# Plain fp32 scores in all four pairs of an attention and feed-forward kernel

## The chip, the core and the metric

The kernel runs on one core of a Trainium2 chip. The metric is device time in microseconds (us) from one launch: 270.18 us is the median of three runs of the kernel before (269.47 to 270.26). One further execution was profiled; it took 270.1 us, of which 268.3 us lie between its first and its last instruction (the span), so 1.8 us lie around the span.

## The reference, cut to what matters

One layer over 1024 rows of width 256: linear causal attention with 16 query heads in 4 groups (4 key and value heads, head width 128), then a feed-forward block with ternary weights, each followed by a residual and a layer norm.

```python
q = (x @ Wq.T); k = (x @ Wk.T); v = (x @ Wv.T)      # 16, 4 and 4 heads of 128
q = q * cos + rotate_half(q) * sin                  # k the same
qf = elu(q) + 1.0
kf = elu(k) + 1.0
# for each row s: state += k_s v_s^T ; z += k_s
# out_s = (q_s . state) / (q_s . z + EPS)
x = layernorm(x + out @ Wo.T)
h1 = x @ w1q.T; h3 = x @ w3q.T                      # w1q, w3q, w2q ternary
x = layernorm(x + (silu(h1) * h3) @ w2q.T)
```

The kernel computes the scan in chunks of 128 rows. Inside a chunk it multiplies the features of the keys and the queries (the scores), masks them causally and multiplies them with the values; what earlier chunks left comes in through the state.

## The kernel before, in words

The 1024 rows are cut into four pairs of two chunks (pair 0 to 3, chunk c = 0 or 1 in each). There are 32 slots, n = 0 to 31: slot n belongs to pair n // 8, head group g = n % 8 // 2 and chunk c = n % 2; j below is n % 8. Each engine runs a program written out by hand: its function `slot(n)` is called for n = 0 to 31, with code before and after for the start and the end. Semaphores join the engines.

TensorE (PE) does this in a slot, in this order: `scores(n)`; `items(n)`, a piece of the projections of the next pair (in pair 3 pieces of the feed-forward block instead); `out_project(n - 2)`; in some slots a turn of keys or of rows; `turn_attn(n - 1)`; `attend(n)`. The line numbers of these in the profile: scores L506 and L523, projections L442 (q and k) and L472 (v), output projection L576, turn of the attended rows L561, attend L542, L544 and L548, feed-forward L611, L618, L637, L644.

Most products that need more than the reduced fp32 (fp32r) are made from halves: an operand a is stored as hi = a rounded to fp32r by ScalarE (ACT) and lo = a - hi, by VectorE (DVE) or GpSimd (POOL), and three fp32r matmuls lo·hi, hi·hi and hi·lo are accumulated. Others are one plain fp32 matmul in the program; the profile shows such a one as two MATMUL records.

The scores are done in both ways. In pair 0 `plain_scores` (L506) multiplies the unsplit features: one plain fp32 matmul of 128 x 512 for the four heads of a group. In pairs 1 to 3 `scores` (L523) takes three fp32r matmuls of 128 x 512 from q_hi, q_lo, kt_hi and kt_lo. For them ACT runs `q_high(n + 1)` in slots 7 to 30 and `k_high` once for each of pairs 1 to 3, and POOL runs `q_low(n + 1)` (L1517) and `k_low` (L1522) behind them.

The features come from a chain for each unit of projection (5 in a pair, k and four groups of q): PE projects; ACT swaps the halves (`swap_halves`, the by_sin copies of L771); POOL multiplies by sine (`times_sin`, L1512); DVE multiplies by cosine (`times_cos`, L1040) and adds (`rotated`, L1047); ACT takes the exponential (`exps`, L821); DVE finishes (`feature`, L1058). The features of the keys of pairs 1 to 3 lie in one buffer, kft; those of pair 0 in a part of x_all. The attended rows take PE's turn (L561), ACT's at_hi (L771), DVE's at_lo (L1133) and PE's output projection (L576).

Of the kernel before, what the change touches and what calls it, by code (L numbers as in the profile page):

```python
# [7 lines left out]
P = 128  # L8
# [41 lines left out]
def build(nc, x_seq, x_t, wk_t, w_in, wo_t, w1_t, w3_t, w13_t, w2_t, w2_rest, masks, tables, out):  # L50
    with ExitStack() as ctx:
# [29 lines left out]
        kft = sb("kft", [P, GROUPS, PT])  # L81
        q_hi = [sb(f"q_hi{i}", [P, REP, P], F32R) for i in range(2)]
        q_lo = [sb(f"q_lo{i}", [P, REP, P], F32R) for i in range(2)]
        kt_hi = [sb(f"kt_hi{i}", [P, GROUPS, PT], F32R) for i in range(2)]
        kt_lo = [sb(f"kt_lo{i}", [P, GROUPS, PT], F32R) for i in range(2)]
# [8 lines left out]
        at_lo = sb("at_lo", [P, GW], F32R)  # L94
        x1t_hi = sb("x1t_hi", [P, KT, S], F32R)
# [18 lines left out]
        kft_first = x_all[:, CHUNKS // 2:, :]  # L114

# [51 lines left out]
        def attn_parts(n):  # L167

            if n == SLOTS - 1:
                return [a[0][:, :, :].rearrange("p h q -> p (h q)") for a in (q_hi, q_lo)]  # L170
            return at_hi[:, :], at_lo[:, :]
# [41 lines left out]
        a_qh = sem("q_high_split")  # L213
        a_kh = sem("kt_high_split")
# [53 lines left out]
        g_ql = sem("q_low_split")  # L268
        g_kl = sem("kt_low_split")
# [137 lines left out]
        def _(pe):  # L407
# [68 lines left out]
            def turn_k(chunk, dst):  # L476
# [14 lines left out]
                for g in range(GROUPS):  # L491
                    k = kft if pair else kft_first
                    last = nc.tensor.transpose(dst[:, g * P:(g + 1) * P], k_cols(k, g, c), ident)  # L493
                last.then_inc(p_kn, 1)

            def plain_scores(n):
                _, g, c = pgc(n)
# [5 lines left out]
                else:  # L503
                    pe.wait_ge(v_qf, unit(0, g + 1) + 1)
                    pe.wait_ge(v_pr, n)
                nc.tensor.matmul(score_ps.rearrange("p (h q) -> p h q", h=REP), k_cols(kft_first, g, c),  # L506
                                 qf[g % 2][:, :, chunk_of(c)], start=True, stop=True).then_inc(p_sc, 1)

            def scores(n):
                pair, g, c = pgc(n)  # L510
                if pair == 0:
                    plain_scores(n)
                    return
                pe.wait_ge(a_qh, n - 7)
                pe.wait_ge(g_ql, n - 7)
                if g == 0 and c == 0:
                    pe.wait_ge(a_kh, pair)
                    pe.wait_ge(g_kl, pair)
                pe.wait_ge(v_pr, n)
# [249 lines left out]
        def _(act):  # L769
# [53 lines left out]
            def q_high(n):  # L823
                pair, g, c = pgc(n)
                act.wait_ge(v_qf, unit(pair, g + 1) + 1)
                if n >= 10:
                    act.wait_ge(p_sc, n - 1)
# [820 lines left out]
```

## Time and profile before

| what | value |
|---|---|
| median of three runs | 270.18 us (269.47 to 270.26) |
| profiled execution | 270.1 us, span 268.3 us |
| PE busy | 259.8 us, 97% of the span |
| DVE busy | 212.5 us, 79% |
| ACT busy | 146.8 us, 55% |
| POOL busy | 131.9 us, 49% |
| granted TensorE clock, mean | 0.996 of full |

Busy time is the sum over an engine's records; matmuls are pipelined, and the end of a record is modelled, so the time that one matmul takes from TensorE is read from start to start, or from the chain of waits, and not from its own duration. The share of time that an engine sat idle before an instruction counts only where PE waits for that instruction in the end.

### The profile page before, as it was taken

The numbers are of one execution on the slowest core, as the hardware profiler recorded it, in microseconds if no ns is written. First come the engines' busy times: TensorE is split into PE (matmuls) and PEld (weight loads), VectorE is DVE, ScalarE is ACT, GpSimd is POOL, SyncE is SP. The second block draws the span as 40 slices with busy tenths as digits, with TensorE's granted clock in tenths as the row PEclk, the third lists the DMA queues.
The fourth block names the chain that finished last, engine by engine and source line by source line (L and its number), as shares of the span: only waits on it lengthen the run. The fifth ranks groups of instructions, "written<-read, shape, count | busy, mean of one in ns | idle before, by whom it ended". The sixth has DMA issues, their size and how long they took to land.

```text
span 268.3 us, 5266 instructions
## 1 busy us (share of the span) xinstructions
PE 259.8 (97%) x2010; PEld 245.3 (91%) x2010; DVE 212.5 (79%) x392; ACT 146.8 (55%) x216; POOL 131.9 (49%) x89
## 2 busy tenths in 40 slices
PE   8999989999999999999999999999999999999992
PEld 8968869988899999999999999999999999999981
DVE  2785999996985979978959699899978859557565
ACT  4595967627473855473735355637274464434751
POOL 1697486724762444529435355184754316213452
PEclk9999999999999999999999999999999999999998
DMA  7946101260300010000000000000000000100102
GB/s 238 412 151 238 39 4 39 87 244 1 120 0 2 0 42 1 2 0 0 2 0 2 1 2 0 5 0 0 2 0 2 0 2 0 43 0 0 42 1 78
DMA packets 5796, 12.10 MB, mean 45 GB/s; under 512 B 546, under 2 KB 2572, under 8 KB 5772
## 3 DMA queue, kind: packets, MB, share of 16 engines
q1 hardware_dynamic: 5628, 11.64, 12.2%
q8 instruction: 16, 0.26, 0.4%
q10 hardware_dynamic: 144, 0.13, 0.1%
q14 instruction: 8, 0.07, 0.1%
HBM read 10.73 MB, written 1.05 MB: 44 GB/s over the span
## 4 chain that ended last, share of the span: by engine, by line
PE 73%; DVE 4%; issue 1%; ACT 1%; POOL 1%; POOLq 0%; ACTq 0%; DVEq 0%
PE ps L576 15%; PE ps L442 13%; PE ps L542 9%; PE ps L544 9%; PE ps L618 6%; PE ps L523 6%; PE ps L561 4%; PE ps L644 3%; PE ps L472 3%; PE ps L548 2%; DVE qf L1058 1%; DVE by_cos L1040 1%; POOL w_hi L1545 1%; PE ps L493 1%; PE ps L586 1%
## 5 line engine op out<-in xcount | busy, mean ns | idle before, releaser
L1512 POOL TENSOR_TENSOR by_sin<-by_sin,cos_sin 128x1024 f32<-128x1024 f32 x18 | 44.0, 2446 | 49.5 <-ACT by_sin L771 49.5
L771 ACT ACTIVATE by_sin<-ps 64x1024 f32<-64x1024 f32 (+1 forms) x40 | 39.1, 978 | 30.2 <-PE ps L442 29.5
L1517 POOL TENSOR_TENSOR q_lo<-qf,q_hi 128x512 fp32r<-128x512 f32 x24 | 35.3, 1469 | 29.9 <-ACT q_hi L771 29.8
L544 PE MATMUL ps<-state,qf 128*128 128x129 f32 x224 | 43.3, 275 | 0.0
L442 PE MATMUL ps<-xc_lo,w_hi 128*128 128x256 f32 x144 | 42.8, 298 | 0.2 <-DVE by_cos L1040 0.2
L442 PE MATMUL ps<-xc_hi,w_lo 128*128 128x256 f32 x144 | 40.7, 282 | 0.0
L442 PE MATMUL ps<-xc_hi,w_hi 128*128 128x256 f32 x144 | 40.6, 282 | 0.0
L576 PE MATMUL ps<-wo_hi,at_lo 128*128 128x256 f32 x124 | 35.2, 284 | 0.6 <-DVE at_lo L1133 0.6
L1040 DVE TENSOR_TENSOR by_cos<-ps,cos_sin 128x1024 f32<-128x1024 f32 x18 | 22.0, 1223 | 17.2 <-ACT by_sin L771 17.1
L576 PE MATMUL ps<-wo_lo,at_hi 128*128 128x256 f32 x124 | 35.0, 282 | 0.0
L576 PE MATMUL ps<-wo_hi,at_hi 128*128 128x256 f32 x124 | 34.8, 281 | 0.0
L544 PEld LDWEIGHTS ps<-state,qf 128*128 128x128 f32 x224 | 34.0, 192 | 0.0
L1545 POOL TENSOR_TENSOR w_hi<-by_cos,w_hi 128x256 fp32r<-128x256 f32 x20 | 14.6, 740 | 34.1 <-ACT w_hi L771 34.1
L442 PEld LDWEIGHTS ps<-xc_lo,w_hi 128*128 128x128 f32 x144 | 27.3, 190 | 3.8 <-issue 3.1
L442 PEld LDWEIGHTS ps<-xc_hi,w_hi 128*128 128x128 f32 x144 | 27.3, 190 | 1.9 <-issue 1.1
L771 ACT ACTIVATE at_hi<-ps 128x512 fp32r<-128x512 f32 x31 | 18.4, 593 | 17.8 <-PE ps L561 17.5
L821 ACT ACTIVATE qf<-by_cos,neg_one 128x1024 f32<-128x1024 f32 x15 | 17.3, 1152 | 19.2 <-PE ps L548 14.2
L442 PEld LDWEIGHTS ps<-xc_hi,w_lo 128*128 128x128 f32 x144 | 27.4, 190 | 0.0
L1133 DVE TENSOR_TENSOR at_lo<-ps,at_hi 128x512 fp32r<-128x512 f32 x31 | 21.2, 682 | 6.4 <-ACT at_hi L771 6.4
L1047 DVE SCALAR_TENSOR_TENSOR by_cos<-by_cos,by_sin 128x1024 f32<-128x1024 f32 x18 | 24.5, 1363 | 1.8 <-POOL by_sin L1512 1.8
L542 PE MATMUL ps<-raw,probs 128*128 128x129 f32 x128 | 24.8, 275 | 0.0
L576 PEld LDWEIGHTS ps<-wo_hi,at_lo 128*128 128x128 f32 x124 | 23.4, 188 | 0.9 <-DVE at_lo L1133 0.8
(156 smaller groups left out, 670.4 us busy)
## 6 DMA issues: line engine op xcount, KB each, us to landing
raw_ffn<-wo_t SPq DMA_DIRECT2D x4, 512.0 KB, 4.2
raw_ffn<-w_t SPq DMA_DIRECT2D x3, 640.0 KB, 4.8
raw_ffn<-w_in SPq DMA_DIRECT2D x3, 512.0 KB, 8.4
xt<-x_t SPq DMA_DIRECT2D x4, 256.0 KB, 3.4
cos_sin<-tables SPq DMA_DIRECT2D x4, 256.0 KB, 3.2
raw<-w_in SPq DMA_DIRECT2D x2, 512.0 KB, 7.0
x_all<-x_seq SPq DMA_DIRECT2D x2, 512.0 KB, 4.1
out<-x_all SPq DMA_DIRECT2D x7, 128.0 KB, 1.7
```

The lines of the kernel that those rows point to most:

```text
L442: last = nc.tensor.matmul(dst[:, h, :], wp[:, k, h * P:(h + 1) * P], xp[:, k, :], start=(k == 0 and m == 0), stop=(k == KT - 1 and m == 2))
L542: last = nc.tensor.matmul(o, probs[:, h * P:(h + 1) * P], values, start=True, stop=chunk == 0)
L544: last = nc.tensor.matmul(o, qf[(GROUPS * pair + g) % 2][:, h, c * P:(c + 1) * P], state[:, g, 0:VW], start=False, stop=True)
L576: last = nc.tensor.matmul(y_ps[:, c, :], ap[:, h * P:(h + 1) * P], wp[:, hh, :], start=(hh == 0 and m == 0 and c == 0), stop=(hh == HEADS ...
L771: return nc.scalar.activation(out_ap, in_ap, ACT.Copy)
L821: nc.scalar.activation(dst, by_cos[u % 2][:, :, :], ACT.Exp, bias=neg_one[:, :]).then_inc(a_ex, 1)
L1040: nc.vector.tensor_tensor(by_cos[u % 2][:, :, :], unit_ps(u), table(pair, 0), ALU.mult).then_inc(v_cos, 1)
L1047: nc.vector.scalar_tensor_tensor(by_cos[u % 2][:, :, :].rearrange(flat), by_cos[u % 2][:, :, :].rearrange(flat), 1.0, by_sin[u % 2][:, :, ...
L1133: nc.vector.tensor_tensor(lo, at_ps, hi.bitcast(F32), ALU.subtract).then_inc(v_al, 1)
L1512: nc.gpsimd.tensor_tensor(by_sin[u % 2][:, :, :], by_sin[u % 2][:, :, :], sin, ALU.mult).then_inc(g_sin, 1)
L1517: nc.gpsimd.tensor_tensor(q_lo[n % 2][:, :, :], qf[(GROUPS * pair + g) % 2][:, :, c * P:(c + 1) * P], q_hi[n % 2][:, :, :].bitcast(F32), A ...
L1545: nc.gpsimd.tensor_tensor(g_lo[i % HC][0:n, :], gate[i % 2][0:n, :], g_hi[i % HC][0:n, :].bitcast(F32), ALU.subtract).then_inc(f_gl, 1)
```

## The change

All scores are now made by one function, `scores`, with one plain fp32 matmul of the unsplit features kft and qf. The halves q_hi, q_lo, kt_hi and kt_lo, the functions `q_high`, `k_high`, `q_low` and `k_low` with their calls, and four semaphores are gone. The features of the keys get two buffers, kft0 and kft1, used by pairs in turn (pair 0 keeps its place in x_all). ACT's `exps` of a key unit waits in pair 3 alone, for the scores and the turns of pair 1, where it waited in pairs 2 and 3 for `k_low`. The last slot's attended rows had borrowed q_hi and q_lo; they get buffers of their own.

```diff
@@ -78,11 +78,7 @@
         by_cos = [sb(f"by_cos{i}", [P, REP, PT]) for i in range(2)]
         by_sin = [sb(f"by_sin{i}", [P, REP, PT]) for i in range(2)]
         qf = [sb(f"qf{i}", [P, REP, PT]) for i in range(2)]
-        kft = sb("kft", [P, GROUPS, PT])
-        q_hi = [sb(f"q_hi{i}", [P, REP, P], F32R) for i in range(2)]
-        q_lo = [sb(f"q_lo{i}", [P, REP, P], F32R) for i in range(2)]
-        kt_hi = [sb(f"kt_hi{i}", [P, GROUPS, PT], F32R) for i in range(2)]
-        kt_lo = [sb(f"kt_lo{i}", [P, GROUPS, PT], F32R) for i in range(2)]
+        kft_of = [sb(f"kft{i}", [P, GROUPS, PT]) for i in range(2)]
         kn_even = sb("kn", [P, 2, GW])
         v1_even = sb("v1", [P, 2, GROUPS, VS])
         state = sb("state", [P, GROUPS, VS])
@@ -92,6 +88,7 @@
         attn = sb("attn", [P, GW])
         at_hi = sb("at_hi", [P, GW], F32R)
         at_lo = sb("at_lo", [P, GW], F32R)
+        last_at = [sb(f"last_at{i}", [P, GW], F32R) for i in range(2)]
         x1t_hi = sb("x1t_hi", [P, KT, S], F32R)
         x1t_lo = sb("x1t_lo", [P, KT, S], F32R)
         unread = x1t_hi[:, :, :].rearrange("p k s -> p (k s)")
@@ -113,6 +110,10 @@
 
         kft_first = x_all[:, CHUNKS // 2:, :]
 
+        def kft(pair):
+            return kft_of[pair % 2] if pair else kft_first
+
+
         v1_odd = raw[:, 0:2 * GROUPS * VS].rearrange("p (c g d) -> p c g d", c=2, g=GROUPS)
         res_at = 2 * GROUPS * VS
         res = raw[:, res_at:res_at + 2 * DM].rearrange("p (c d) -> p c d", c=2)
@@ -167,7 +168,7 @@
         def attn_parts(n):
 
             if n == SLOTS - 1:
-                return [a[0][:, :, :].rearrange("p h q -> p (h q)") for a in (q_hi, q_lo)]
+                return [a[:, :] for a in last_at]
             return at_hi[:, :], at_lo[:, :]
 
         H_BANK = [0, 1] * HC + [0, 1, 4, 5, 0, 1, 6, 4, 5, 0, 1, 6]
@@ -489,39 +486,22 @@
                 else:
                     pe.wait_ge(a_v, 2 * pair + 1)
                 for g in range(GROUPS):
-                    k = kft if pair else kft_first
-                    last = nc.tensor.transpose(dst[:, g * P:(g + 1) * P], k_cols(k, g, c), ident)
+                    last = nc.tensor.transpose(dst[:, g * P:(g + 1) * P], k_cols(kft(pair), g, c), ident)
                 last.then_inc(p_kn, 1)
 
-            def plain_scores(n):
-                _, g, c = pgc(n)
+            def scores(n):
+                pair, g, c = pgc(n)
                 if n == 0:
                     pe.wait_ge(v_qf0[0], 1)
                     pe.wait_ge(v_qf0[1], 1)
 
                     pe.wait_ge(a_v, 2)
                 else:
-                    pe.wait_ge(v_qf, unit(0, g + 1) + 1)
+                    pe.wait_ge(v_qf, unit(pair, g + 1) + 1)
                     pe.wait_ge(v_pr, n)
-                nc.tensor.matmul(score_ps.rearrange("p (h q) -> p h q", h=REP), k_cols(kft_first, g, c),
-                                 qf[g % 2][:, :, chunk_of(c)], start=True, stop=True).then_inc(p_sc, 1)
-
-            def scores(n):
-                pair, g, c = pgc(n)
-                if pair == 0:
-                    plain_scores(n)
-                    return
-                pe.wait_ge(a_qh, n - 7)
-                pe.wait_ge(g_ql, n - 7)
-                if g == 0 and c == 0:
-                    pe.wait_ge(a_kh, pair)
-                    pe.wait_ge(g_kl, pair)
-                pe.wait_ge(v_pr, n)
-                qh, ql = [a[n % 2][:, :, :].rearrange("p h q -> p (h q)") for a in (q_hi, q_lo)]
-                kh, kl = k_cols(kt_hi[pair % 2], g, c), k_cols(kt_lo[pair % 2], g, c)
-                for m, (kp, qp) in enumerate([(kl, qh), (kh, qh), (kh, ql)]):
-                    last = nc.tensor.matmul(score_ps, kp, qp, start=(m == 0), stop=(m == 2))
-                last.then_inc(p_sc, 1)
+                nc.tensor.matmul(score_ps.rearrange("p (h q) -> p h q", h=REP), k_cols(kft(pair), g, c),
+                                 qf[(GROUPS * pair + g) % 2][:, :, chunk_of(c)],
+                                 start=True, stop=True).then_inc(p_sc, 1)
 
             def attend(n):
                 pair, g, c = pgc(n)
@@ -809,30 +789,16 @@
                 pair, r = divmod(u, UNITS)
                 act.wait_ge(v_ro, u + 1)
                 if r == 0:
-                    if pair >= 2:
-                        act.wait_ge(a_kn, 2 * pair)
-                        act.wait_ge(g_kl, pair - 1)
-                    dst = kft[:, :, :]
+                    if pair >= 3:
+                        act.wait_ge(a_kn, 2 * pair - 2)
+                        act.wait_ge(p_sc, 8 * (pair - 1))
+                    dst = kft(pair)[:, :, :]
                 else:
                     m = GROUPS * pair + r - 1
                     if m >= 2:
                         act.wait_ge(p_o, 2 * m - 2)
                     dst = qf[m % 2][:, :, :]
                 nc.scalar.activation(dst, by_cos[u % 2][:, :, :], ACT.Exp, bias=neg_one[:, :]).then_inc(a_ex, 1)
-
-            def q_high(n):
-                pair, g, c = pgc(n)
-                act.wait_ge(v_qf, unit(pair, g + 1) + 1)
-                if n >= 10:
-                    act.wait_ge(p_sc, n - 1)
-                src = qf[(GROUPS * pair + g) % 2][:, :, c * P:(c + 1) * P]
-                copy(q_hi[n % 2][:, :, :], src).then_inc(a_qh, 1)
-
-            def k_high(pair):
-                act.wait_ge(v_qf, unit(pair, 0) + 1)
-                if pair >= 2:
-                    act.wait_ge(p_sc, 8 * (pair - 1))
-                copy(kt_hi[pair % 2][:, :, :], kft[:, :, :]).then_inc(a_kh, 1)
 
             def copy_k(chunk, src):
                 pair, c = divmod(chunk, 2)
@@ -920,10 +886,6 @@
                     exps(nxt)
                 if j == 6 and more:
                     exps(nxt + 1)
-                    if pair:
-                        k_high(pair + 1)
-                if 7 <= n < SLOTS - 1:
-                    q_high(n + 1)
                 if j == 0:
                     swap_halves(unit(pair, 3))
                 if j == 0 and pair:
@@ -948,8 +910,6 @@
                     swap_halves(nxt + 2)
                 if n == 1:
                     split_weight(6)
-                if n == 6:
-                    k_high(1)
                 if n == 10:
                     sum_weights()
                 if j == 4 and pair == PAIRS - 1:
@@ -1052,7 +1012,7 @@
             def feature(u):
 
                 pair, r = divmod(u, UNITS)
-                dst = qf[(GROUPS * pair + r - 1) % 2] if r else kft
+                dst = qf[(GROUPS * pair + r - 1) % 2] if r else kft(pair)
                 dve.wait_ge(a_ex, u + 1)
                 flat = "p h t -> p (h t)"
                 nc.vector.scalar_tensor_tensor(dst[:, :, :].rearrange(flat), dst[:, :, :].rearrange(flat), 1.0,
@@ -1511,17 +1471,6 @@
                 sin = cs[pair % 2][:, 1, :].unsqueeze(1).to_broadcast([P, REP, PT])
                 nc.gpsimd.tensor_tensor(by_sin[u % 2][:, :, :], by_sin[u % 2][:, :, :], sin, ALU.mult).then_inc(g_sin, 1)
 
-            def q_low(n):
-                pair, g, c = pgc(n)
-                pool.wait_ge(a_qh, n - 7)
-                nc.gpsimd.tensor_tensor(q_lo[n % 2][:, :, :], qf[(GROUPS * pair + g) % 2][:, :, c * P:(c + 1) * P],
-                                        q_hi[n % 2][:, :, :].bitcast(F32), ALU.subtract).then_inc(g_ql, 1)
-
-            def k_low(pair):
-                pool.wait_ge(a_kh, pair)
-                nc.gpsimd.tensor_tensor(kt_lo[pair % 2][:, :, :], kft[:, :, :],
-                                        kt_hi[pair % 2][:, :, :].bitcast(F32), ALU.subtract).then_inc(g_kl, 1)
-
             def power(pair):
                 pool.wait_ge(v_ve, pair + 1)
                 nc.gpsimd.tensor_tensor(rstd[:, :], veps[:, :], neg_half[:, :], ALU.pow).then_inc(g_rs, 1)
@@ -1551,8 +1500,6 @@
                 more = pair + 1 < PAIRS
                 if j == 3 and pair:
                     power(pair - 1)
-                if 7 <= n < SLOTS - 1:
-                    q_low(n + 1)
                 if (n == 1) if pair == 0 else (j == 0):
                     times_sin(unit(pair, 3))
                 if n == 2:
@@ -1573,8 +1520,6 @@
                     wait_split(pool, K)
                     wait_split(pool, Q0)
                     nc.gpsimd.memset(v1_odd[:, :, :, HD:VS], 1.0).then_inc(g_set, 1)
-                if j == 6 and more:
-                    k_low(pair + 1)
                 if not more and j >= 2:
                     i = 2 * (j - 2)
                     gate_low(i)
```

On PE, at the start of slot 8 (the first score of pair 1), before. The column after the operation names what is written and read; L442 is the projection that follows.

```order
L548 MATMUL ps<-v,kn 128x129
L523 MATMUL ps<-q_hi,kt_lo 128x512
L523 MATMUL ps<-q_hi,kt_hi 128x512
L523 MATMUL ps<-q_lo,kt_hi 128x512
L442 MATMUL ps<-xc_lo,w_hi 128x256
```

And now:

```order
L528 MATMUL ps<-v,kn 128x129
L502 MATMUL ps<-qf,kft 128x512
L439 MATMUL ps<-xc_lo,w_hi 128x256
L439 MATMUL ps<-xc_hi,w_hi 128x256
L439 MATMUL ps<-xc_hi,w_lo 128x256
```

Three instructions became one; what stands before and behind is the same.

On ACT from slot 6 to the start of slot 8, before (by_sin is a swap of halves for the unit of slot 6, raw is the turned keys of pair 1, xc_hi the half of the next x, at_hi belongs to the attended rows, qf is the exponential of slot 8):

```order
L771 ACTIVATE by_sin<-ps 64x1024 x2
L771 ACTIVATE kt_hi<-kft 128x1024
L771 ACTIVATE raw<-ps 128x512
L771 ACTIVATE at_hi<-ps 128x512
L771 ACTIVATE q_hi<-qf 128x512
L771 ACTIVATE raw<-ps 128x512
L771 ACTIVATE xc_hi<-xt 128x512
L771 ACTIVATE at_hi<-ps 128x512
L821 ACTIVATE qf<-by_cos,neg_one 128x1024
```

And now:

```order
L751 ACTIVATE by_sin<-ps 64x1024 x2
L751 ACTIVATE raw<-ps 128x512
L751 ACTIVATE at_hi<-ps 128x512
L751 ACTIVATE raw<-ps 128x512
L751 ACTIVATE xc_hi<-xt 128x512
L751 ACTIVATE at_hi<-ps 128x512
L801 ACTIVATE qf<-by_cos,neg_one 128x1024
```

kt_hi and q_hi are gone, and the rest keeps its order; kt_hi stood behind the swap by_sin and not ahead of it.

On POOL from slot 4 to slot 11, before (by_sin is `times_sin`, rstd the power of the layer norm):

```order
L1512 TENSOR_TENSOR by_sin<-by_sin,cos_sin 128x1024 x2
L1522 TENSOR_TENSOR kt_lo<-kft,kt_hi 128x1024
L1517 TENSOR_TENSOR q_lo<-qf,q_hi 128x512 x2
L1512 TENSOR_TENSOR by_sin<-by_sin,cos_sin 128x1024
L1517 TENSOR_TENSOR q_lo<-qf,q_hi 128x512
L1512 TENSOR_TENSOR by_sin<-by_sin,cos_sin 128x1024
L1517 TENSOR_TENSOR q_lo<-qf,q_hi 128x512
L1527 TENSOR_TENSOR rstd<-veps,neg_half 128x2
```

And now, from slot 4 into pair 3:

```order
L1472 TENSOR_TENSOR by_sin<-by_sin,cos_sin 128x1024 x4
L1476 TENSOR_TENSOR rstd<-veps,neg_half 128x2
L1472 TENSOR_TENSOR by_sin<-by_sin,cos_sin 128x1024 x5
L1476 TENSOR_TENSOR rstd<-veps,neg_half 128x2
L1472 TENSOR_TENSOR by_sin<-by_sin,cos_sin 128x1024 x5
```

Only the sines and the small power of the layer norm are left; a sine no longer stands behind a q_lo or a kt_lo.

## Rows read from the trace of the kernel before

**Rows 1.** The page: span; engine shares; granted clock in 40 slices (tenths).
```profile
span 268.3 us, 5266 instructions
PE 259.8 (97%) x2010; PEld 245.3 (91%) x2010; DVE 212.5 (79%) x392; ACT 146.8 (55%) x216; POOL 131.9 (49%) x89
...
PEclk9999999999999999999999999999999999999998
```

**Rows 2.** The page: the chain of waits by line, shares of the span.
```profile
PE ps L576 15%; PE ps L442 13%; PE ps L542 9%; PE ps L544 9%; PE ps L618 6%; PE ps L523 6%; PE ps L561 4%; PE ps L644 3%; PE ps L472 3%; PE ps L548 2%; DVE qf L1058 1%; DVE by_cos L1040 1%; POOL w_hi L1545 1%; PE ps L493 1%; PE ps L586 1%
```

**Rows 3.** Windows: from:to, length, busy of PE, PEld, DVE, ACT, POOL, clock, DMA.
```profile
66.00:72.70 6.70, 6.13 (x51) 5.69 (x50) 6.09 (x9) 2.58 (x5) 6.37 (x3) 1.00 0.36 120
72.70:240.00 167.30, 167.30 (x1346) 162.74 (x1345) 138.06 (x255) 89.44 (x132) 77.24 (x51) 1.00 0.01 4
240.00:268.30 28.30, 22.82 (x175) 20.87 (x173) 17.70 (x52) 12.38 (x29) 10.66 (x15) 0.96 0.09 29
```

**Rows 4.** The chain in order of time: start, length, engine, tile, line, instructions.
```profile
59.91 0.86 PE ps L506 x2
60.77 1.44 PE ps L442 x12
...
73.06 0.70 PE ps L523 x3
...
80.47 0.69 PE ps L523 x3
81.15 2.88 PE ps L442 x24
```

**Rows 5.** Windows on PE from L548's start to L442's second start: length, busy, clock.
```profile
72.68:73.72 1.04, 1.04 (x8) 1.00 0.00 0
59.53:60.73 1.20, 1.20 (x8) 1.00 0.07 26
```

**Rows 6.** Groups of score matmuls: count, busy us, mean ns of one, idle before.
```profile
L523 PE MATMUL ps<-q_hi,kt_lo 128*128 128x512 f32 x24 | 11.4, 476 | 0.0
L523 PE MATMUL ps<-q_lo,kt_hi 128*128 128x512 f32 x24 | 9.5, 395 | 0.0
L523 PE MATMUL ps<-q_hi,kt_hi 128*128 128x512 f32 x24 | 9.4, 391 | 0.0
L506 PE MATMUL ps<-qf,x_all 128*128 128x512 f32 x16 | 8.2, 593 | 0.0
```

**Rows 7.** Timelines of ACT, DVE, POOL, PE, slots 6 and 7: start, length.
```profile
62.24 2.05 ACT L771 ACTIVATE by_sin<-ps 64x1024 f32<-64x1024 f32 x2 [1.08 <-PE ps L442]
...
64.33 1.23 DVE L1040 TENSOR_TENSOR by_cos<-ps,cos_sin 128x1024 f32<-128x1024 f32 x1 [2.61 <-ACT by_sin L771]
65.47 2.36 DVE L1058 SCALAR_TENSOR_TENSOR qf<-qf,by_cos 128x1024 f32<-128x1024 f32 x1
67.75 0.68 DVE L1133 TENSOR_TENSOR at_lo<-ps,at_hi 128x512 fp32r<-128x512 f32 x1
...
64.37 2.37 POOL L1512 TENSOR_TENSOR by_sin<-by_sin,cos_sin 128x1024 f32<-128x1024 f32 x1 [9.23 <-ACT by_sin L771]
66.71 3.36 POOL L1522 TENSOR_TENSOR kt_lo<-kft,kt_hi 128x1024 fp32r<-128x1024 f32 x1
...
68.48 0.39 PE L576 MATMUL ps<-wo_hi,at_lo 128*128 128x256 f32 x1 [0.57 <-DVE at_lo L1133]
```

**Rows 8.** Timelines of DVE and POOL in slot 8: a feature beside q_lo.
```profile
75.11 2.18 DVE L1058 SCALAR_TENSOR_TENSOR qf<-qf,by_cos 128x1024 f32<-128x1024 f32 x1
...
74.91 1.29 POOL L1517 TENSOR_TENSOR q_lo<-qf,q_hi 128x512 fp32r<-128x512 f32 x1 [2.54 <-ACT q_hi L771]
```

**Rows 9.** Timelines of DVE and PE in slot 10, where PE has least room.
```profile
90.45 0.68 DVE L1133 TENSOR_TENSOR at_lo<-ps,at_hi 128x512 fp32r<-128x512 f32 x1
92.73 1.21 DVE L1058 SCALAR_TENSOR_TENSOR qf<-qf,by_cos 128x1024 f32<-128x1024 f32 x1
...
91.25 0.33 PE L576 MATMUL ps<-wo_hi,at_lo 128*128 128x256 f32 x1
```

More of the change, by code:

```diff
@@ L212, in build @@
         a_ex0 = [sem(f"first_chunk_exp_ready{u}") for u in range(2)]
-        a_qh = sem("q_high_split")
-        a_kh = sem("kt_high_split")
         a_kn = sem("k_natural_copied")
@@ L267, in build @@
         g_sin0 = sem("first_q_chunk_times_sin")
-        g_ql = sem("q_low_split")
-        g_kl = sem("kt_low_split")
         g_set = sem("odd_v_ones_set")
```

## The prediction, made before the changed kernel ran

> **What bounds the kernel now.** I read the page first. TensorE is busy for 97% of the span, and its granted clock is 9 tenths or more (of 2.4 GHz) in every slice but the last [rows 1]. The reader is to see that no other engine comes near: DVE has 79%, ACT 55%, POOL 49%. The chain that ended last says the same by its lines: L576, L442, L542, L544, L618 and L523, all TensorE, carry most of it [rows 2]. As a share of busy time hides stages with other limits, I cut the span into windows next. From 72.70 to 240.00 us, where pairs 1 to 3 have their slots, PE is busy for 167.30 of 167.30 us; in the 6.70 us ahead of that it lacks 0.57 us; behind it, in the last 28.30 us, it lacks 28.30 - 22.82 = 5.48 us [rows 3]. So in the stretch that the change touches a us of TensorE's time is a us of the kernel, and work taken from ACT, POOL or DVE is worth only what PE waits for them. Then the chain in order of time gives the price of one score of each kind [rows 4], two windows check it [rows 5], and the timelines around the one real wait say whether it goes [rows 7].
>
> **Removed: three fp32r matmuls in each of 24 slots.** The scores of slots 8 to 31 are 24 groups of three instructions, 72 in all, x24 three times [rows 6]. In the chain one group takes 0.69 or 0.70 us [rows 4]; I take 0.695. **Added: one plain fp32 matmul of the same 128 x 512 in each.** The kernel does this already in pair 0 (eight scores, 16 records, two for each) [rows 6], with the same shape, the same strides of qf and the same neighbours. There the chain gives 0.86 us for it [rows 4]. The difference is 0.86 - 0.695 = +0.165 us.
>
> Is there a further price at the border between plain fp32 and fp32r? The projection that follows takes 1.44 us for 12 matmuls behind a plain score and 2.88 us for 24, twice 1.44, behind a split one [rows 4]: no. A second reading that needs no border: from the start of L548 ahead of a score to the start of the second L442 behind it, both windows hold the same neighbours; they are 1.20 us with a plain score and 1.04 us with a split one, difference +0.16 [rows 5], both at full clock. Sum for TensorE: 24 x 0.165 = +4.0 us (24 x 0.16 = +3.8 by the second reading). In three slots the score is followed by a v projection and in six by the feed-forward block; both start with fp32r matmuls as L442 does, and I take the same price. Were each of these nine borders worth 0.05 us more or less, that would be 0.45 us: it stays inside the range.
>
> The trace sets a full fp32 score at 0.86 us for 512 columns and an fp32r pass at 0.695 / 3 = 0.232 us [rows 4]. The Trainium skill (FP8 and Floating Point Precision, TensorE Precision Notes) says that a true fp32 product takes four passes through the array. By that rule and passes of equal length the difference would be one pass, 0.232 us, or 24 x 0.232 = +5.6 us, against +4.0 by the rows; the rows have the plain score 0.07 us shorter than four such passes, and I go by them.
>
> **Removed: ACT's q_high and k_high, POOL's q_low and k_low.** These are 27 instructions on each engine. PE waited for none of them: all three L523 groups show an idle of 0.0 before them [rows 6]. So their direct worth is nothing. What they could give back is through DVE, if they hold it up where PE waits for DVE. The one such place is slot 7: PE's L576 starts at 68.48 after 0.57 us of idle, for at_lo, which DVE started only at 67.75 since the feature ahead of it took 2.36 us instead of 1.21 [rows 7, 9]. It is tempting to blame kt_lo, which ran on POOL from 66.71 [rows 7]. But look at the sums. The sine by_sin ran on POOL from 64.37 for 2.37 us, to 66.74. From there to the end of the feature, 65.47 + 2.36 = 67.83, are 1.09 us, about the length of an undisturbed feature. So DVE stood still until the sine had ended and ran while kt_lo waited for it, which is why kt_lo took 3.36 us. Slot 8 shows the same: q_lo ends at 74.91 + 1.29 = 76.20, and the feature at 75.11 + 2.18 = 77.29, again 1.09 later [rows 8]. In these rows the one that starts first goes through, and the other waits. The sine stays; it is let go by the swap on ACT that ends at 62.24 + 2.05 = 64.29 [rows 7], and kt_hi stood behind that swap in ACT's order. So nothing of this chain moves, and the 0.57 us stay. I count 0, with -0.6 as the other end, should the feature be let in at 66.7 only because of how the two ops met.
>
> The Trainium skill (GPSIMD Engine Reference, Key points) has GpSimd share its SBUF interfaces with VectorE, with contention where a DVE instruction has two SBUF inputs, as the feature (qf and by_cos) has. A rule of plain sharing would make both slower while they overlap, and taking kt_lo away would then save part of the stall, up to 0.57 us; the sums above speak for one after the other.
>
> **New waits.** The score now waits for the features themselves (earlier than their halves, so no later than before) and, as before, for the probs of the slot before. kft has two buffers, and `exps` of a key unit waits for less than before. Buffers of qf are set free by attend, as before, which comes after the score. The mask on DVE gets its scores 0.165 us later in each slot, but attend stands behind items and the output projection, which are longer than 1.4 us each [rows 4], and these move by the same amount. The place with least room is slot 10: at_lo ends at 90.45 + 0.68 = 91.13, and L576 reads it at 91.25 [rows 9]. PE has by then lost 3 x 0.165 = 0.5 us that DVE can only partly lose, so this room gets wider, not smaller. I count 0.
>
> **The tail.** From 240 us on nothing is edited but the place where the last attended rows lie. What PE waits for there follows from PE's own progress, so it moves back as a whole. Cost 0.
>
> **Sum.** Span 268.3 + 4.0 = 272.3 us; with the 1.8 us around it 270.1 + 4.0 = 274.1 us. The profiled execution lies 0.08 us under the median of the runs, 270.18, so I leave it at 274.1.
>
> **The rivals.**
> (a) The mean durations tell the price. By them a split score is 476 + 391 + 395 = 1262 ns and a plain one 2 x 593 = 1186 ns [rows 6], so 24 scores would save 24 x 0.076 = 1.8 us: 268.3 us. This is the case on the other side, not slower; it decides if scores cost what their records last, in place of what they keep from the next instruction. Against it: these records overlap (three of 0.39 to 0.48 us within 0.70 us of chain), and both readings by starts say the opposite.
> (b) The stall of slot 7 goes with kt_lo: 274.1 - 0.6 = 273.5 us. For it: the overlap in time. Against it: the sums of lengths above.
> (c) Four full passes: +5.6, so 275.7 us. For it: only if pair 0's 0.86 us were short for a reason that pairs 1 to 3 lack. Against it: same shape, same tiles, same clock.
> (d) A sine now starts the moment its swap ends, where it stood behind a q_lo or kt_lo, and shuts DVE out at a new place for up to 2.37 us. Priced by what PE lost so in slot 7, 0.57 us for one such lock, two of them give 274.1 + 1.1 = 275.2 us. Against it: DVE gains the locks by q_lo and kt_lo that go.
> (e) The relief of ACT, POOL and DVE makes up for PE's 4.0 us: no change, 270.1 us. Against it: PE's idle in reach is 0.57 us [rows 3], for the 5.48 us at the end lie behind the last edit.
>
> **How the numbers follow.** Forecast 274.1 us: 0.70. (a) 0.03, (b) 0.10, (c) 0.06, (d) 0.08, (e) 0.03. The forecast's own spread is that of the price, 3.8 to 4.1 us, and of the runs, whose three values span 0.8 us: about 273.5 to 274.7. For 8 in 10 I take in (b) and (d), and leave out (a), (c) and (e), 0.12: 273.0 to 275.3 us. A difference under 0.3% (0.8 us) can't be told from none here. Slower by more than that are the forecast, (b), (c) and (d): 0.94; same is (e), 0.03; faster is (a), 0.03.
>
> **What would show it right or wrong.** Right: in the chain after, 32 plain scores of 0.86 us each, from 72.7 us on too; the distance from L548 to the second projection matmul behind a score at 1.20 us in pair 1; PE still without idle between slots 8 and 31; the wait of L576 in slot 7 still about 0.57 us at 68.5, with the feature still at about 2.3 us; the stretch from the first score of pair 1 to the end of slot 31 longer by 4.0 us, and the tail of the same length. Wrong: a score in pairs 1 to 3 of another length than 0.86 us, a new wait of PE for DVE, or a stall in slot 7 that is gone.

## The result: slower by 3.6 us, by the price of the score

The changed kernel takes 273.43 us (median of 4 runs, 272.58 to 273.58); the kernel before, run beside it, 269.83 us (4 runs, 269.47 to 270.26). The ratio is 1.0133, with a 95% interval of 1.0115 to 1.0151, which is 3.1 to 4.1 us. Forecast were 274.1 us and +4.0 us, with a range of 273.0 to 275.3 us. The time lies inside this range, but just under the forecast's own spread of 273.5 to 274.7, and it is nearer to the 273.5 us of rival (b) than to 274.1; so the time alone doesn't tell these two apart, and the traces have to. Of the gap of 0.67 us some 0.3 is the base: the kernel before took 269.83 us here, and the sum started from 270.1. Where a run lay far above the fastest of its kernel (one of 431.98 us and one of 1466.54 us below, and the two longest of the last experiment), the ratio leaves it out.

| us | before | after | difference |
|---|---|---|---|
| median | 269.83 | 273.43 | +3.60 |
| profiled execution | 270.1 | 273.56 | +3.46 |
| its span | 268.3 | 271.8 | +3.5 |
| PE busy | 259.8 | 263.1 | +3.3 |
| DVE busy | 212.5 | 206.7 | -5.8 |
| ACT busy | 146.8 | 131.6 | -15.2 |
| POOL busy | 131.9 | 88.0 | -43.9 |

Three engines lost 65 us of work between them, and the kernel got slower. The page of the changed kernel, its busy line and the chain of waits by line, which answer to [rows 1, 2]:

```profile
span 271.8 us, 5136 instructions
PE 263.1 (97%) x1986; PEld 240.3 (88%) x1986; DVE 206.7 (76%) x392; ACT 131.6 (48%) x189; POOL 88.0 (32%) x62
...
PE ps L556 15%; PE ps L439 13%; PE ps L522 9%; PE ps L524 9%; PE ps L502 8%; PE ps L598 6%; PE ps L541 4%; PE ps L624 3%; PE ps L469 3%; PE ps L528 2%; DVE qf L1018 1%; DVE by_cos L1000 1%; POOL w_hi L1494 1%; PE ps L489 1%; PE ps L566 1%
```

L502 is the score now, 8% of the chain, in all four pairs; TensorE is still the engine that is busy for 97%.

The windows of the changed kernel, cut at the same places of the program as [rows 3] (columns: length, busy of PE, PEld, DVE, ACT, POOL, granted clock, DMA):

```profile
66.00:72.50 6.50, 5.94 (x50) 5.69 (x49) 5.89 (x10) 1.60 (x3) 0.45 (x1) 1.00 0.39 124
72.50:243.30 170.80, 170.80 (x1319) 158.00 (x1318) 132.21 (x254) 75.83 (x107) 39.07 (x26) 1.00 0.01 4
243.30:271.80 28.50, 23.02 (x176) 21.06 (x174) 17.71 (x52) 12.38 (x29) 10.65 (x15) 0.94 0.09 28
```

The middle window is 3.5 us longer and still has no idle of PE (170.80 of 170.80), though POOL is busy in it for 39.07 us where it was for 77.24. Ahead of it PE lacks 6.50 - 5.94 = 0.56 us (0.57 before), behind it 28.50 - 23.02 = 5.48 us (5.48 before). Neither stretch of waiting took notice of the change.

The chain of the changed kernel around the first slots (start, length, line), which answers to [rows 4]:

```profile
59.63 0.86 PE ps L502 x2
60.49 1.44 PE ps L439 x12
...
80.36 0.86 PE ps L502 x2
81.22 2.87 PE ps L439 x24
```

A plain score costs 0.86 us in pair 1 as in pair 0, and the 24 projection matmuls behind it 2.87 us. The windows from the start of L528 to the second start of L439 (of PE; the first in slot 9, the second in slot 6), which answer to [rows 5], are 1.20 us each:

```profile
79.97:81.17 1.20, 1.20 (x7) 1.00 0.00 0
59.26:60.46 1.20, 1.20 (x8) 1.00 0.09 31
```

**Where the last tenths are.** From the start of the score of slot 8 to that of slot 31 the profiled executions need 236.68 - 72.62 = 164.06 us after and 233.29 - 72.82 = 160.47 before, +3.59 for 23 scores, 0.156 each. In 21 of these slots the distance from one score to the next grew by 0.14 to 0.18 us, 0.162 on average; in slots 10 and 29 it grew by 0.11 and 0.08 only. PE's timelines show why. In slot 10, the place with least room [rows 9], the first output projection no longer starts with a short hold (0.33 us before, 0.28 after). And the score of slot 29 stood in front of a short wait of the feed-forward block: from L561 to the second L618 there are 219.79 - 218.43 = 1.36 us before, and from L541 to the second L598 222.92 - 221.50 = 1.42 after, +0.06 in place of +0.16. PE of the kernel before:

```profile
218.43 0.60 PE L561 MATMUL ps<-const,attn 128*128 128x128 f32 x4
218.78 0.47 PE L523 MATMUL ps<-q_hi,kt_lo 128*128 128x512 f32 x1
...
219.57 0.39 PE L618 MATMUL ps<-x1t_lo,w_hi 128*128 128x256 f32 x1
219.79 0.29 PE L618 MATMUL ps<-x1t_hi,w_hi 128*128 128x256 f32 x1
```

PE of the changed kernel at the same place and in slot 10:

```profile
221.50 0.60 PE L541 MATMUL ps<-const,attn 128*128 128x128 f32 x4
221.94 1.02 PE L502 MATMUL ps<-qf,kft 128*128 128x512 f32 x2
222.64 0.44 PE L598 MATMUL ps<-x1t_lo,w_hi 128*128 128x256 f32 x1
222.92 0.28 PE L598 MATMUL ps<-x1t_hi,w_hi 128*128 128x256 f32 x1
...
91.47 0.28 PE L556 MATMUL ps<-wo_hi,at_lo 128*128 128x256 f32 x1
```

Before, the second feed-forward matmul starts 219.79 - 218.78 = 1.01 us behind the start of the score, where the other split scores ahead of this block have 0.88 to 0.91: the first was held for about 0.11 us. The weight load of L618 starts at 219.57 too, after 0.28 us without a weight load, released by DVE's L1243. After, the distance is 222.92 - 221.94 = 0.98 us, as behind every other plain score ahead of this block (0.97 or 0.98): the longer score covers the wait. The profiled execution of the changed kernel also came to its first score 0.26 us sooner (19.47 against 19.73), in a stretch that the change doesn't touch; it is why the span grew by 3.5 us and not by 3.8. What it comes of isn't shown.

### The profile page after: what moved, and what is told of

Same layout as the page of the kernel before. It is cut to its first block, busy times and chain, and to the rows that moved or that the text cites. A ratio compares the mean times of both kernels' runs of the same rounds, so it can differ in the third digit from the quotient of the medians.

```text
span 271.8 us, 5136 instructions
## 1 busy us (share of the span) xinstructions
PE 263.1 (97%) x1986; PEld 240.3 (88%) x1986; DVE 206.7 (76%) x392; ACT 131.6 (48%) x189; POOL 88.0 (32%) x62
## 4 chain that ended last, share of the span: by engine, by line
PE 73%; DVE 4%; issue 1%; ACT 1%; POOL 1%; POOLq 0%; ACTq 0%; DVEq 0%
PE ps L556 15%; PE ps L439 13%; PE ps L522 9%; PE ps L524 9%; PE ps L502 8%; PE ps L598 6%; PE ps L541 4%; PE ps L624 3%; PE ps L469 3%; PE ps L528 2%; DVE qf L1018 1%; DVE by_cos L1000 1%; POOL w_hi L1494 1%; PE ps L489 1%; PE ps L566 1%
## 5 line engine op out<-in xcount | busy, mean ns | idle before, releaser
L1472 POOL TENSOR_TENSOR by_sin<-by_sin,cos_sin 128x1024 f32<-128x1024 f32 x18 | 43.1, 2394 | 111.9 <-ACT by_sin L751 111.9
L439 PE MATMUL ps<-xc_lo,w_hi 128*128 128x256 f32 x144 | 49.2, 342 | 0.4 <-POOL w_lo L1454 0.2
L439 PE MATMUL ps<-xc_hi,w_hi 128*128 128x256 f32 x144 | 40.7, 282 | 0.0
L439 PE MATMUL ps<-xc_hi,w_lo 128*128 128x256 f32 x144 | 40.6, 282 | 0.0
L439 PEld LDWEIGHTS ps<-xc_lo,w_hi 128*128 128x128 f32 x144 | 27.4, 191 | 7.1 <-issue 7.1
L439 PEld LDWEIGHTS ps<-xc_hi,w_hi 128*128 128x128 f32 x144 | 27.5, 191 | 5.0 <-issue 4.9
L1494 POOL TENSOR_TENSOR w_hi<-by_cos,w_hi 128x256 fp32r<-128x256 f32 x20 | 14.6, 739 | 44.2 <-ACT w_hi L751 44.2
L439 PEld LDWEIGHTS ps<-xc_hi,w_lo 128*128 128x128 f32 x144 | 27.5, 191 | 0.0
L502 PE MATMUL ps<-qf,kft 128*128 128x512 f32 x48 | 24.6, 593 | 0.0
L556 PEld LDWEIGHTS ps<-wo_hi,at_hi 128*128 128x128 f32 x124 | 23.5, 190 | 0.1
```

Source lines behind the costliest of these rows:

```text
L439: last = nc.tensor.matmul(dst[:, h, :], wp[:, k, h * P:(h + 1) * P], xp[:, k, :], start=(k == 0 and m == 0), stop=(k == KT - 1 and m == 2))
L556: last = nc.tensor.matmul(y_ps[:, c, :], ap[:, h * P:(h + 1) * P], wp[:, hh, :], start=(hh == 0 and m == 0 and c == 0), stop=(hh == HEADS ...
L1472: nc.gpsimd.tensor_tensor(by_sin[u % 2][:, :, :], by_sin[u % 2][:, :, :], sin, ALU.mult).then_inc(g_sin, 1)
L1494: nc.gpsimd.tensor_tensor(g_lo[i % HC][0:n, :], gate[i % 2][0:n, :], g_hi[i % HC][0:n, :].bitcast(F32), ALU.subtract).then_inc(f_gl, 1)
```

## The experiments

"Before" is always the median of the runs made beside an experiment, 269.82 to 269.88 us.

**The price of each kind of score, by doubling it.** In the changed kernel:

```diff
+                for _ in range(2 if pair else 1):
+                    last = nc.tensor.matmul(score_ps..., k_cols(kft(pair), g, c), qf[...], start=True, stop=True)
```

> The changed kernel with the plain score matmul of pairs 1 to 3 issued twice into the same place (24 more plain scores; the second writes over the first). Theory (a score costs what it keeps from the next instruction): 24 x 0.86 = +20.6 us on the changed kernel, so about 24.3 us above the kernel before. Rival (its records' mean durations are the price): 24 x 1.186 = +28.5 us. Rival (a good part hides beside waits): clearly under +20.

Measured: 293.88 us (293.54 to 294.71), 20.45 us above the changed kernel: 20.45 / 24 = 0.852 us for one plain score.

In the kernel before:

```diff
-                for m, (kp, qp) in enumerate([(kl, qh), (kh, qh), (kh, ql)]):
-                    last = nc.tensor.matmul(score_ps, kp, qp, start=(m == 0), stop=(m == 2))
+                for m, (kp, qp) in enumerate(2 * [(kl, qh), (kh, qh), (kh, ql)]):
+                    last = nc.tensor.matmul(score_ps, kp, qp, start=(m % 3 == 0), stop=(m % 3 == 2))
```

> The kernel before with the three fp32r score matmuls of pairs 1 to 3 issued twice (72 more; the second group starts anew). Theory: 24 x 0.695 = +16.7 us on the kernel before. Rival by mean durations: 24 x 1.262 = +30.3 us. With the run that doubles the plain score this gives the price of the change with everything else left as it is: the theory says 20.6 - 16.7 = 3.9 us, the rival by durations 28.5 - 30.3 = -1.8 us.

Measured: 285.88 us (285.31 to 286.60), 16.0 us above the kernel before: 0.667 us for one group of three. By the two runs the change is worth 20.45 - 16.0 = 4.45 us; each of the differences to the kernel before is good to some 0.5 us, so this agrees with 3.6 and with 4.0 alike, and it is far from -1.8. The chain of waits gives the same with less noise. The run with the plain score twice:

```profile
81.22 1.72 PE ps L503 x4
```

The run with the split score twice:

```profile
81.31 1.38 PE ps L523 x6
```

Two plain scores take 1.72 us, two split ones 1.38 (0.69 for three passes): 0.17 us apart for each. The rival that took the mean durations of the records (1186 and 1262 ns [rows 6]) for the price is out by 8 and by 14 us. What a matmul takes from a busy TensorE is its distance to the next start.

**A fourth fp32r pass.** In the kernel before:

```diff
-                for m, (kp, qp) in enumerate([(kl, qh), (kh, qh), (kh, ql)]):
+                for m, (kp, qp) in enumerate([(kl, qh), (kh, qh), (kh, ql), (kl, ql)]):
```

> The kernel before with a fourth fp32r matmul, low half by low half, in each split score. Theory: the pass costs 0.23 us, 24 x 0.232 = +5.6 us on the kernel before, so it is slower than the changed kernel by 1.7 us, and a plain fp32 score is cheaper than four fp32r passes. Rival (a plain score is four equal passes): the two kernels take the same time.

Measured: 274.83 us (274.37 to 275.58), ratio 1.0198 (1.0178 to 1.0219), 4.95 us above the kernel before and 1.4 above the changed one. The chain of that run:

```profile
79.75 0.92 PE ps L523 x4
80.67 1.42 PE ps L442 x12
```

Four fp32r passes keep 0.92 us, one plain fp32 matmul 0.86. So the change trades three passes for something a little cheaper than four. The whole kernel grew by less than 24 times the pass, 4.95 us in place of 5.6; from the score of slot 8 to that of slot 31 its trace has 165.43 us, 4.96 more than before, 0.216 for each of the 23. The Trainium skill (FP8 and Floating Point Precision, TensorE Precision Notes) counts four passes for a true fp32 product. If a pass is as long as an fp32r pass, the trace agrees within 7%. But 7% of a score is 0.06 us, times 24, and so the sum by that rule, +5.6 us, which was rival (c), missed the 3.6 us by more than the rows did.

**The halves put back, but unread.** In the changed kernel `q_high`, `k_high`, `q_low` and `k_low` run again at their old places, behind waits of their own, with kt_hi and kt_lo in one buffer each; no score reads them:

```diff
+                if 7 <= n < SLOTS - 1:
+                    q_high(n + 1)                 # ACT; k_high in slots 6, 14, 22
...
+                if 7 <= n < SLOTS - 1:
+                    q_low(n + 1)                  # POOL; k_low in slots 6, 14, 22
...
+                if n >= 8:
+                    pe.wait_ge(g_ql, n - 7)       # in attend: qf may be written again
```

> The changed kernel with the 54 instructions for the halves of k and q put back on ACT and POOL at their old places; no score reads them, and attend alone waits for the low half of its slot, which is done before. Theory: their removal was worth nothing, so this kernel takes the time of the changed kernel (3.6 us above the kernel before, within 0.5). Rival (the relief of ACT, POOL and DVE gave back a part of TensorE's 3.8 to 4.0 us): slower than the changed kernel by 0.5 us or more.

Measured: 273.23 us (272.81 to 273.35), ratio to before 1.0123 (1.0109 to 1.0137), against 273.43 of the changed kernel. Its windows, of the whole loop (columns as above):

```profile
72.00:243.00 171.00, 171.00 (x1322) 158.20 (x1321) 138.53 (x255) 89.74 (x132) 76.62 (x51) 1.00 0.02 4
```

POOL is back at 76.62 us in the loop and ACT at 89.74, and the time is that of the changed kernel: taking those 54 instructions away was worth nothing, within the 0.6 us or so that the two intervals leave. The traces are sharper: from the score of slot 8 to that of slot 31 this kernel needs 164.06 us, the same as the changed one, and the feature of slot 6 takes 2.35 us in both. The other side of the same trade follows: the 3.6 us are TensorE's alone.

**POOL's halves gone, TensorE's work the same.** In the kernel before, the score multiplies high by high three times, so it has less precision, and `q_low` and `k_low` are left out, with the waits for them:

```diff
-                for m, (kp, qp) in enumerate([(kl, qh), (kh, qh), (kh, ql)]):
+                for m, (kp, qp) in enumerate([(kh, qh), (kh, qh), (kh, qh)]):
...
-                if 7 <= n < SLOTS - 1:
-                    q_low(n + 1)
...
-                if j == 6 and more:
-                    k_low(pair + 1)
```

> The kernel before without the low halves of k and q (27 instructions of POOL); each split score multiplies high by high three times, so PE's work is unchanged and the scores have less precision. Theory: POOL was not waited for, and the stall of PE in slot 7 comes of the sine, not of kt_lo, so it stays at 0.57 us: 0.0 us (within 0.3) on the kernel before. Rival (kt_lo holds the feature in slot 7): that stall is gone, -0.5 us. Rival (relief of DVE pays elsewhere too): more than -0.8 us.

Measured: 269.82 us (11 runs, 269.05 to 270.25), ratio 0.9999 (0.9989 to 1.0009). And the stall of slot 7 is still there, though kt_lo is not. DVE and then POOL of that run, slots 6 and 7:

```profile
65.14 2.36 DVE L1056 SCALAR_TENSOR_TENSOR qf<-qf,by_cos 128x1024 f32<-128x1024 f32 x1
67.42 0.68 DVE L1131 TENSOR_TENSOR at_lo<-ps,at_hi 128x512 fp32r<-128x512 f32 x1
...
64.05 2.37 POOL L1510 TENSOR_TENSOR by_sin<-by_sin,cos_sin 128x1024 f32<-128x1024 f32 x1 [9.23 <-ACT by_sin L769]
```

The feature takes 2.36 us as before, with nothing on POOL beside it after 64.05 + 2.37 = 66.42. Then it needs until 65.14 + 2.36 = 67.50, 1.08 us, nearly its whole undisturbed length of 1.22. Had the two shared evenly while they overlapped, from 65.14 to 66.42, about half of the feature would have been done by then. Rival (b) falls.

**The feature ahead of the sine.** In the changed kernel, DVE in slot 6:

```diff
                     if pair == 0:
-                        times_cos(7)
                         feature(6)
+                        times_cos(7)
```

> The changed kernel with the feature of unit 6 ahead of the cosine of unit 7 on DVE in slot 6: it then runs before the sine of unit 7 starts on POOL. Theory (a DVE instruction with two SBUF inputs waits until the POOL instruction that started first has ended): the feature takes 1.2 us in place of 2.3, at_lo starts about 1 to 2 us earlier, the 0.56 us stall of PE in slot 7 goes, and the kernel takes 0.5 to 0.6 us less than the changed one. Rival (both engines share evenly, and the length comes from the data's place): the feature stays near 2.3 us. Rival (the stall moves to the next wait): feature short, time unchanged.

Measured: 272.85 us (272.78 to 272.96), ratio to before 1.0112 (1.0098 to 1.0126), 0.58 us under the changed kernel. The two intervals alone would not clear such a difference of noise; the trace does. DVE, PE and POOL of that run:

```profile
61.45 1.22 DVE L1018 SCALAR_TENSOR_TENSOR qf<-qf,by_cos 128x1024 f32<-128x1024 f32 x1
64.15 1.23 DVE L1000 TENSOR_TENSOR by_cos<-ps,cos_sin 128x1024 f32<-128x1024 f32 x1 [1.48 <-ACT by_sin L751]
65.29 0.68 DVE L1093 TENSOR_TENSOR at_lo<-ps,at_hi 128x512 fp32r<-128x512 f32 x1
...
67.57 0.28 PE L556 MATMUL ps<-wo_hi,at_lo 128*128 128x256 f32 x1
...
64.19 2.38 POOL L1472 TENSOR_TENSOR by_sin<-by_sin,cos_sin 128x1024 f32<-128x1024 f32 x1 [9.22 <-ACT by_sin L751]
```

The feature takes 1.22 us, at_lo starts 2.17 us sooner than in the changed kernel (65.29 against 67.46), and PE's output projection follows its neighbour with no idle. From the score of slot 7 to that of slot 8 PE needs 6.61 us, where the changed kernel needs 7.44: the stall was worth 0.83 us, not the 0.56 that stand as idle in front of its record. The end of the record ahead of a wait is modelled and hides part of it; from start to start the output projection came 68.19 - 67.35 = 0.84 us behind its neighbour, where 0.12 is usual, and 0.11 more were lost behind its first matmul. The cosine, which reads PSUM and one SBUF tile, ran beside the sine (64.19 to 66.57) for its usual 1.23 us: not every DVE instruction is held.

**The same move in the kernel before**, which makes a version that beats both:

> The kernel before (split scores in pairs 1 to 3) with the feature of unit 6 ahead of the cosine of unit 7 on DVE in slot 6. In the changed kernel this move gave 273.43 - 272.85 = 0.58 us. Theory: the same stall of PE in slot 7 goes here, -0.5 to -0.6 us on the kernel before, 269.3 us. Rival (it only pays with POOL free of the halves): no change.

Measured: 269.07 us (10 runs, 268.15 to 269.41), ratio 0.9972 (0.9957 to 0.9987): 0.75 us faster, with an interval of 0.35 to 1.2. The stall is gone there too, and slot 7 takes 6.53 us in place of 7.36, so the gain doesn't need POOL free of the halves. This trace also shows the other side of the wait: kt_lo, which ran 3.36 us beside the held feature before [rows 7], takes 2.40 us where no DVE instruction with two SBUF inputs meets it.

**A second move that went wrong.** PE's longest wait in pair 0 is that of the turn in slot 2 (1.25 us), behind DVE's low half of x. That half takes 2.29 us there (from 33.61), while POOL works on L1494 until 35.35; in the run with the half moved it meets no POOL instruction and takes 0.68. In the kernel before:

```diff
-                if n == 2:
-                    split_x(1)
                 if n:
                     normalise(n - 1)
                 mask(n)
+                if n == 2:
+                    split_x(1)
```

> The kernel before with DVE's low half of x of pair 1 behind the mask of slot 2 instead of ahead of the normalising of slot 1's rows. Theory: the turn of attended rows in slot 2, for which PE sat idle 1.25 us, starts up to 1.25 us earlier: -0.8 to -1.3 us. Rival (what DVE does later in pair 0 is late instead, above all the chain to the scores of slot 5 and the projections behind it): -0.3 us to +1 us, with the wait of PE in a later slot of pair 0.

Measured: 272.82 us (271.73 to 274.45), ratio 1.011 (1.0094 to 1.0126): 3.0 us slower, outside what was expected and outside the rival's +1 us. Both moves together were run twice:

> The kernel before, with two moves on DVE: in slot 6 the feature of unit 6 ahead of the cosine of unit 7 (so it runs before the sine on POOL starts), and in slot 2 the low half of x ahead of nothing that PE waits for, behind the mask instead of ahead of the normalising. Theory: the idle of PE before the output projection of slot 7 (0.57 us) and most of that before the turn of slot 2 (1.25 us, of which DVE's low half of x takes 1.1 to 2.2) go: -1.2 to -1.8 us on the kernel before. Rival (these stalls are filled by the next wait of the same chain): no change.

Measured the first time: 272.06 us (7 runs, six of them 270.78 to 273.57, one 1466.54), ratio 1.0079 (1.0052 to 1.0107).

> Both moves of DVE in the kernel before, once more, as the earlier run of this pair of moves met a disturbed chip. Theory: the two gains add, -1.3 to -1.9 us on the kernel before. Rival: the slower time of the earlier run (+2.2 us) was the kernel's own.

Measured the second time: 271.54 us (12 runs, 268.06 to 273.91), ratio 1.0031 (1.0000 to 1.0062). The gains didn't add: both times a gain of 1.2 us or more was expected, and the kernel got slower. The run with the x half alone shows why. DVE, POOL and PE of that run:

```profile
50.17 1.22 DVE L1047 SCALAR_TENSOR_TENSOR by_cos<-by_cos,by_sin 128x1024 f32<-128x1024 f32 x1
51.30 3.41 DVE L1058 SCALAR_TENSOR_TENSOR qf<-qf,by_cos 128x1024 f32<-128x1024 f32 x1
54.80 1.23 DVE L1040 TENSOR_TENSOR by_cos<-ps,cos_sin 128x1024 f32<-128x1024 f32 x1
...
51.28 2.35 POOL L1512 TENSOR_TENSOR by_sin<-by_sin,cos_sin 128x1024 f32<-128x1024 f32 x1 [1.04 <-ACT by_sin L771]
...
35.75 0.60 PE L561 MATMUL ps<-const,attn 128*128 128x128 f32 x4
...
56.17 0.55 PE L442 MATMUL ps<-xc_lo,w_hi 128*128 128x256 f32 x1 [3.21 <-DVE by_cos L1040]
```

The turn of slot 2 did start without a wait, at 35.75. But PE, and ACT's swap behind it, came some 1.2 us sooner to slot 5, and DVE only 0.4: POOL's sine now started at 51.28 (52.52 before) and DVE's feature at 51.30 (51.68 before), so the sine was first. The feature was shut out until the sine ended at 53.63 and took 3.41 us in place of 1.22; the cosine behind it came late, and PE, whose projection needs the bank that the cosine frees, stood for 3.21 us and started 56.17 - 54.36 = 1.81 us later than in the kernel before. This is the mechanism of rival (d), a sine let go at a new moment that shuts DVE out, at a place where PE has no room. What followed cost some 2.5 us more: from the score of slot 5 to that of slot 6 there are 12.12 us where the kernel before has 6.57, 5.55 more, and only 3.05 of them lie ahead of the projection's first matmul. The granted clock of the same run in windows of PE (length, busy, clock):

```profile
54.00:55.00 1.00, 0.00 (x0) 0.98 0.77 251
55.00:56.00 1.00, 0.00 (x0) 0.50 0.92 319
...
58.00:59.00 1.00, 1.00 (x7) 0.50 0.45 160
...
60.00:62.00 2.00, 2.00 (x12) 0.55 0.06 23
62.00:64.00 2.00, 2.00 (x20) 1.00 0.00 0
```

Within the wait TensorE's granted clock fell to 0.50 (1.2 GHz), and it came back to 2.4 GHz just before 62 us, so that some 5.6 us of matmuls, from 56.17 on, ran at half speed. The kept trace of both moves (271.98 us) has the same meeting, the sine at 50.89 and the feature at 50.92 with 3.40 us, and the same wait of 3.21 us, up to 55.78; but there the clock was back sooner. Its windows:

```profile
54.00:56.00 2.00, 0.22 (x1) 0.82 0.99 336
56.00:58.00 2.00, 2.00 (x10) 0.50 0.64 218
58.00:60.00 2.00, 2.00 (x16) 0.82 0.09 32
60.00:62.00 2.00, 2.00 (x20) 1.00 0.00 0
```

There the low clock cost about 4.34 - 3.05 = 1.3 us (slot 5 takes 10.91 us, 4.34 more than before). The 12 runs of both moves spread over 5.9 us, and an estimate from these distances sorts them. The two moves save 1.66 us in slot 2 and 0.84 in slot 7, slot 4 grows by 0.3, and the wait in slot 5 costs 3.05: with the clock up all along that is +0.85 us, 270.7, and three runs took 270.50 to 270.70 us, with mean clocks of 0.994. With the low clock come the seven of 271.48 to 273.91 us, with mean clocks of 0.985 to 0.991. Without the wait in slot 5 the sum is -2.2 us, 267.6; the two fastest runs, 268.06 and 268.22 us, lie nearest to it. So a high clock alone doesn't explain those two: in them the sine presumably came behind the feature, for the two start only 0.02 to 0.03 us apart in the traces. No trace of such a run was kept, and no run holds the clock fixed, so this sorting isn't shown.

## Why the prediction was right

- **The bound.** PE had no idle in the loop before and has none now; every us it gained in work shows in the time.
- **The price of a score.** 0.86 us for a plain one and 0.695 for a split one were read from pair 0 and pair 1 of the same trace. The changed kernel shows 0.86, doubling gives 0.852, and the doubled split score 0.69 in the chain. The term of the sum was a little large: 24 x 0.165 = +4.0 was forecast, +3.6 measured (3.1 to 4.1). Over 23 scores the traces show 3.59, where 23 x 0.165 is 3.80: 0.13 of the missing 0.2 us is what slots 10 and 29 gave back, and the rest comes of a price of 0.162 in the other slots. I had said for slot 10 that its room gets wider and counted 0; it was worth 0.05 us.
- **The borders to the next fp32r matmul.** Taken at nothing for the v projection and the feed-forward block too. From the matmul ahead of the score to the second one behind it, these slots grew by 0.16 to 0.18 us, as the others did, but for slot 29. The v projection stands right behind a score in two slots, 10 and 18, and not in three as the prediction says; nothing in the sum hangs on it.
- **The relief of ACT and POOL.** Forecast 0; the run with unread halves gives 273.23 against 273.43 us, and the kernel without the low halves has the ratio 0.9999. Rival (e) falls.
- **The stall of slot 7.** Forecast to stay: 0.56 us after, with the feature at 2.35 us, and 0.57 before. This is what separates the forecast from rival (b), which the time alone would fit as well. Its size was read too small: by starts it is 0.83 us. As it stayed, that didn't enter the sum. That the sine and not kt_lo causes it was argued from sums of lengths; two runs showed it, one without kt_lo (stays) and one with the feature moved (goes, 0.58 us). The Trainium skill (GPSIMD Engine Reference, Key points) speaks of contention between GpSimd and DVE instructions with two SBUF inputs; the runs show what form it has here.
- **The tail.** 5.48 us without PE work in both.
- **Rival (d)** didn't occur in the changed kernel, but a run on the side showed it to be real and its price underrated: I had put one lock at 0.57 us, and where it met PE with no room PE stood for 3.21 us and lost clock besides. The price should have been bounded by the length of the sine and by what hangs on the engine that it holds.

## What to carry to other kernels

Where TensorE is busy throughout, price a change of matmuls by starts, from the chain or from a window with the same neighbours, and never by the mean duration of the records: here these had the wrong sign. Work taken from engines that TensorE didn't wait for gave nothing back here, though it was 65 us; look for the few waits that TensorE has, and for what starts a fraction earlier once they go. The same holds for a wait: its worth is the distance between starts on both sides of it, 0.83 us here where the idle in front of the record says 0.56. A move that takes a wait away must be checked for the next meeting of a DVE instruction with two SBUF inputs and a POOL instruction, for it can cost more than it gave.

## What the runs showed of the hardware

- One plain fp32 matmul of 128 x 512 keeps TensorE for 0.86 us at full clock (0.852 by doubling), one fp32r pass of the same shape for 0.23 (0.69 for three in the chain, 0.667 by doubling, 0.92 for four).
- A DVE instruction with two SBUF inputs that met a running POOL tensor_tensor did not run slower beside it, it waited for its end: 2.36 us in place of 1.22, the rest after the end being 1.08; where the sine had just started, 3.41 us. The other way round, POOL's kt_lo took 3.36 us behind such a DVE instruction and 2.40 without one. A cosine from PSUM and SBUF was not held (1.23 us).
- TensorE's granted clock fell to 0.50 (1.2 GHz) within a wait of 3.21 us and was back at 1.00 just before 62 us, after some 5.6 us of matmuls; in the run with both moves it fell within the same wait and was back before 59 us, after some 3 us of matmuls; in the kernel before, a wait of 1.25 us in the same pair left it at 1.00.
